# Adapter rows of a LoRA feed-forward layer: gathered by GpSimd into SBUF instead of staged through DRAM, and a reordered opening

## The diff under test

The DRAM buffers `b_sel` and `bd_sel` are gone. GpSimd computes row numbers from the adapters' numbers and gathers, four times for each tile, 128 rows of 1 KB of `b_gu` into SBUF, already in the four groups of partitions; `bd_raw` is gathered by four more after the loop. The host lays out A features first, so SyncE loads it in eight blocks of 128 partitions x 512 bytes straight into `a_raw`, and the eight transposes, as well as the eleven for the down projection's A rows, are gone; GpSimd loads and splits those between its gathers. The first weights are issued by ScalarE and GpSimd, tile 1's come in four pieces, and the opening's order is now: first half of tiles 0 and 1, second half of tile 0, A products, second half of tile 1, adapter products. The t pieces are copied for two pairs at once.

```diff
-A_BY_POOL = 7
-WARM_UP = 9
+WARM_UP = 10
+AD_LOADS_AFTER = 3
+AD_SPLITS_AFTER = (5, 6, 7, 8)
...
-        b_raw = slots("b_raw", [P, 2, NPAIR, P], F32, 12 * KB)
-        b_st = slots("b_st", [P, 2, NPAIR, P], F32R, 16 * KB)
+        b_raw = slots("b_raw", [P, NPAIR, 2, P], F32, 12 * KB)
+        b_st = slots("b_st", [P, NPAIR, 2, P], F32R, 16 * KB)
...
-        a_nat = at("a_nat", [P, 2, D], F32, st + 16 * KB)
+        a_raw = at("a_raw", [P, BATCH, KD, 2, RANK], F32, st + 16 * KB)
...
-        b_sel = nc.dram_tensor("b_sel", (2, P, FPAD), F32).ap()
-        bd_sel = nc.dram_tensor("bd_sel", (P, D), F32).ap()
...
             for k in range(KD):
                 sp.dma_start(x_raw[:, k, 0:HALF], x_t[:, k, 0:HALF]).then_inc(dma_x0[k], 16)
-                if k == 0:
-                    sp.dma_start(itok_sb[:], itok).then_inc(dma_itok, 16)
-                else:
-                    sp.dma_start(w_raw[0][:, :, k], w_gu[0, :, :, k]).then_inc(dma_w_first[k], 16)
-            sp.wait_ge(dma_itok, 16)
-            for b in range(A_BY_POOL, BATCH):
-                adapter = sp.value_load(itok_sb[0:1, b:b + 1], min_val=0, max_val=ADAPTERS - 1)
-                sp.dma_start(a_nat[RANK * b:RANK * b + RANK], a_gu[bass.ds(adapter, 1)]).then_inc(dma_a_sp, 16)
+            for k in range(KD):
+                sp.dma_start(w_raw[1][:, :, k], w_gu[1, :, :, k]).then_inc(dma_w_first[1][k], 16)
             for k in range(KD):
                 sp.dma_start(x_raw[:, k, HALF:T], x_t[:, k, HALF:T]).then_inc(dma_x1[k], 16)
-            sp.dma_start(const_sb[:], consts).then_inc(dma_const, 16)
-            sp.dma_start(w_raw[1][:], w_gu[1]).then_inc(dma_w[1], 16)
+            sp.wait_ge(dma_itok, 16)
             for b in range(BATCH):
                 adapter = sp.value_load(itok_sb[0:1, b:b + 1], min_val=0, max_val=ADAPTERS - 1)
-                sp.dma_start(b_sel[:, RANK * b:RANK * b + RANK], b_gu[bass.ds(adapter, 1)]).then_inc(dma_bsel, 16)
-            def load_b(cols, slot):
-                for q in range(4):
-                    src = b_sel.rearrange("m (p r) f -> r (m p) f", p=NPAIR)[:, :, cols]
-                    dst = b_raw[slot][32 * q:32 * q + 32].rearrange("r m p f -> r (m p) f")
-                    sp.dma_start(dst, src).then_inc(dma_b[slot], 16)
-            sp.wait_ge(dma_bsel, 16 * BATCH)
-            load_b(slice(0, P), 0)
-            load_b(slice(P, 2 * P), 1)
+                sp.dma_start(a_raw[:, b].rearrange("q k m r -> q (k m r)"),
+                             a_gu[bass.ds(adapter, 1)]).then_inc(dma_a, 16)
+            sp.dma_start(const_sb[:], consts).then_inc(dma_const, 16)
...
-                sp.wait_ge(b_hi, f - 1)
-                sp.wait_ge(b_lo, 2 * f - 2)
-                load_b(bass.ds(f * P, P), slot)
...
-            sp.wait_ge(dma_bdsel, 16 * BATCH)
-            for q in range(4):
-                sp.dma_start(bd_raw[32 * q:32 * q + 32], bd_sel.rearrange("(p r) o -> r p o", p=NPAIR)).then_inc(dma_bd, 16)
...
-            pool.dma_start(w_raw[0][:, :, 0], w_gu[0, :, :, 0]).then_inc(dma_w_first[0], 16)
-            pool.wait_ge(dma_itok, 16)
-            adapters = []
-            for b in range(BATCH):
-                adapters.append(pool.value_load(itok_sb[0:1, b:b + 1], min_val=0, max_val=ADAPTERS - 1))
-                if b >= A_BY_POOL:
-                    continue
-                pool.dma_start(a_nat[RANK * b:RANK * b + RANK], a_gu[bass.ds(adapters[b], 1)]).then_inc(dma_a, 16)
-            for b in range(BATCH):
-                pool.dma_start(ad_nat[RANK * b:RANK * b + RANK], a_dn[bass.ds(adapters[b], 1)]).then_inc(dma_ad, 16)
-            for b in range(BATCH):
-                pool.dma_start(bd_sel[RANK * b:RANK * b + RANK], b_dn[bass.ds(adapters[b], 1)]).then_inc(dma_bdsel, 16)
+            for k in range(2, KD):
+                pool.dma_start(w_raw[0][:, :, k], w_gu[0, :, :, k]).then_inc(dma_w_first[0][k], 16)
+            pool.dma_start(itok_sb[:], itok).then_inc(dma_itok, 16)
+            pool.dma_start(itok_own[:], itok_rows).then_inc(dma_rows, 16)
+            pool.dma_start(row_sb[:], row_base).then_inc(dma_rows, 16)
+            pool.wait_ge(dma_rows, 32)
+            nc.gpsimd.tensor_scalar(itok_first[:], itok_own[:], RANK, None, ALU.mult).then_inc(row_step, 1)
+            pool.wait_ge(row_step, 1)
+            nc.gpsimd.tensor_tensor(row_of[:], row_sb[:], itok_first[:].unsqueeze(1).broadcast_to([P, FT, NPAIR]),
+                                    ALU.add).then_inc(row_step, 1)
+            pool.wait_ge(row_step, 2)
+            def load_b(f):
+                for p in range(NPAIR):
+                    nc.gpsimd.indirect_dma_start(
+                        b_raw[f % 2][:, p].rearrange("q m f -> q (m f)"), None, b_gu,
+                        bass.IndirectOffsetOnAxis(ap=row_of[:, f, p:p + 1], axis=0)).then_inc(dma_b[f % 2], 16)
+            def load_ad():
+                pool.wait_ge(dma_itok, 16)
+                for b in range(BATCH):
+                    adapter = pool.value_load(itok_sb[0:1, b:b + 1], min_val=0, max_val=ADAPTERS - 1)
+                    pool.dma_start(ad_raw[:, b].rearrange("q f r -> q (f r)"),
+                                   a_dn[bass.ds(adapter, 1)]).then_inc(dma_ad, 16)
+            def split_ad(b):
+                own = ad_st[:].rearrange("q (f p) c r -> q f p c r", p=NPAIR)[:, :, b // 2]
+                nc.gpsimd.tensor_copy(own[:, :, 0:3, ranks(b)],
+                                      ad_raw[:, b].unsqueeze(2).broadcast_to([P, FT, 3, RANK])).then_inc(ad_hi, 1)
+                pool.wait_ge(ad_hi, b + 1)
+                nc.gpsimd.tensor_tensor(own[:, :, 3, ranks(b)], ad_raw[:, b],
+                                        own[:, :, 0, ranks(b)].bitcast(F32), ALU.subtract).then_inc(ad_lo, 1)
+            pool.wait_ge(dma_x1[KD - 1], 16)
+            load_b(0)
+            load_b(1)
+            for f in range(2, FT):
+                pool.wait_ge(b_hi, f - 1)
+                pool.wait_ge(b_lo, 2 * f - 2)
+                load_b(f)
+                if f == AD_LOADS_AFTER:
+                    load_ad()
+                if f == AD_SPLITS_AFTER[0]:
+                    pool.wait_ge(dma_ad, 16 * BATCH)
+                if f in AD_SPLITS_AFTER:
+                    for b in range(2):
+                        split_ad(2 * AD_SPLITS_AFTER.index(f) + b)
+            pool.wait_ge(up_ready, 2 * FT)
+            for p in range(NPAIR):
+                nc.gpsimd.indirect_dma_start(
+                    bd_raw[:, p], None, b_dn,
+                    bass.IndirectOffsetOnAxis(ap=row_of[:, 0, p:p + 1], axis=0)).then_inc(dma_bd, 16)
...
+            for k in range(2):
+                act_e.dma_start(w_raw[0][:, :, k], w_gu[0, :, :, k]).then_inc(dma_w_first[0][k], 16)
             act_e.wait_ge(warm_set, 1)
             nc.scalar.activation(warm[:, P:P + 1], warm[:, 0:1], ACT.Silu)
+            def w_first_high(u, k):
+                act_e.wait_ge(dma_w_first[u][k], 16)
+                copy(w_hl[u][:, 0, :, k], w_raw[u][:, :, k]).then_inc(w_hi, 1)
             for k in range(KD):
                 x_high(k, 0)
-                act_e.wait_ge(dma_w_first[k], 16)
-                copy(w_hl[0][:, 0, :, k], w_raw[0][:, :, k]).then_inc(w_hi, 1)
+                w_first_high(0, k)
+            for k in range(KD):
+                w_first_high(1, k)
             for k in range(KD):
                 x_high(k, 1)
-            split_w(1, 1, 1)
+            act_e.wait_ge(dma_a, 16 * BATCH)
             for m in range(2):
-                act_e.wait_ge(a_tr, KD * (m + 1))
-                copy(a_st[:, :, m, 0, :], ps[:, 4 + m].rearrange("p (n c) -> p n c", c=32)).then_inc(a_hi, 1)
-            for p in range(NPAIR):
-                act_e.wait_ge(t_masked, p + 1)
-                copy(t_st[0:64, p, 0], t_raw[0:64, p]).then_inc(t_hi, 1)
-                copy(t_st[64:128, p, 1], t_raw[64:128, p]).then_inc(t_hi, 1)
-                copy(t_st[64:96, p, 0], t_raw[0:32, p]).then_inc(t_hi, 1)
-                copy(t_st[0:32, p, 1], t_raw[64:96, p]).then_inc(t_hi, 1)
+                for par in range(2):
+                    copy(a_part(a_st, m, 0, par), a_own(m, par)).then_inc(a_hi, 1)
             split_b(0, 0, 1)
+            for g in range(2):
+                two = slice(2 * g, 2 * g + 2)
+                act_e.wait_ge(t_masked, 2 * g + 2)
+                copy(t_st[0:64, two, 0], t_raw[0:64, two]).then_inc(t_hi, 1)
+                copy(t_st[64:128, two, 1], t_raw[64:128, two]).then_inc(t_hi, 1)
+                copy(t_st[64:96, two, 0], t_raw[0:32, two]).then_inc(t_hi, 1)
+                copy(t_st[0:32, two, 1], t_raw[64:96, two]).then_inc(t_hi, 1)
             split_b(1, 1, 1)
...
-                act_e.wait_ge(ad_tr, 4 * g + n)
-                copy(ad_st[:, 16 * g:16 * g + 4 * n, 0:3, :],
-                     rows3(ps[:, 4 + g, 0:n * P].rearrange("p (n c) -> p n c", c=32))).then_inc(ad_hi, 1)
...
-            w_low(1, 1)
             for m in range(2):
```

(170 more changed lines are left out.)

18 lines of the change are left out of this document (6 added, 12 removed).

## The program it belongs to

```python
def lora_add(base, inp, A, B):                      # SCALE = 0.5
    Ab, Bb = A[0][lora_indices], B[0][lora_indices] # rows of the chosen adapter
    t = einsum('bri,bni->bnr', Ab, inp)
    return base + einsum('bor,bnr->bno', Bb, t) * SCALE
gate = lora_add(x @ W_gate.T, x, A_gate, B_gate)    # W: 1376 x 512
up   = lora_add(x @ W_up.T, x, A_up, B_up)
act  = silu(gate) * up
down = lora_add(act @ W_down.T, act, A_down, B_down)
x = x + (down @ W.T + bias + 8 weighted LoRA terms)  # folded into W
c = per sequence: x @ (W1.T + coeff * sign(mask)) + b
x = x + routed 64 experts of rank 16 on c, top 16 gates
```

## Where the time went without the edit

| | |
|---|---|
| median of three runs | 396.89 us (396.65 to 399.26) |
| profiled execution, from first to last instruction (span; it has no other time of its own) | 396.2 us |
| TensorE busy | 366.1 us, 92% |
| VectorE, ScalarE, GpSimd busy | 197.7, 146.8, 89.9 us |
| TensorE busy in 40 to 60 us / 60 to 100 us | 7.19 of 20 / 40.00 of 40 us |
| granted clock, mean over the span | 0.969 |
| landing of the one A block that SyncE loads, by the view of DMA issues | 4.0 us |
| one steady tile (adapter products at 147.57 and 159.49 us) | 11.9 us |
| matmul of 512 columns, from start to start, at the slow and at the fast pace | 0.43 and 0.23 us |

### One profiled run, no edit

The page is one execution under the profiler, slowest core; times in us unless marked ns, Lnnn a source line. Parts: engine busy times, 40 slices in busy tenths (PEclk is TensorE's granted clock), DMA queues, the critical chain, the costliest instruction groups (busy, mean ns, idle before and its releaser), DMA issues.

```text
span 396.2 us, 4843 instructions
## 1 busy us (share of the span) xinstructions
PE 366.1 (92%) x1713; PEld 305.5 (77%) x1713; DVE 197.7 (50%) x292; ACT 146.8 (37%) x198; POOL 89.9 (23%) x52
## 2 busy tenths in 40 slices
PE   8797069999999999999999999998689999999996
PEld 6585058888888888899888888886568888888885
DVE  4352046743454433565445525569968887541011
ACT  5343045542343332544555346236425244311100
POOL 3620000000000000000537272098913125202200
PEclk9989559999999999999999999999999999999999
DMA  7911387433331100374751620901004201301111
GB/s 220 272 70 54 98 213 141 117 96 106 106 106 65 41 0 13 147 185 162 319 165 45 193 113 29 395 2 53 0 2 156 58 22 39 99 2 52 53 53 53
DMA packets 24947, 40.77 MB, mean 103 GB/s; under 512 B 2722, under 2 KB 15010, under 8 KB 23618
## 3 DMA queue, kind: packets, MB, share of 16 engines
q1 hardware_dynamic: 24146, 38.98, 31.2%
q0 software_dynamic: 784, 1.57, 1.6%
HBM read 38.44 MB, written 3.80 MB: 107 GB/s over the span
## 4 chain that ended last, share of the span: by engine, by line
PE 83%; SPq 6%; DMA 6%; issue 2%; ACT 1%; DVE 1%; ACTq 0%
PE ps L868 25%; PE ps L869 25%; PE ps L870 25%; DMA b_sel<-b_gu 5%; PE ps L993 3%; PE ps L887 3%; SPq L243 2%; SPq L244 1%; PE ps L1085 1%; DMA b_raw<-b_sel 1%; SPq L251 1%; ACT xs_hl L398 1%; SPq L229 0%; PE ps L1030 0%; SPq L233 0%
## 5 line engine op out<-in xcount | busy, mean ns | idle before, releaser
L371 POOL TENSOR_TENSOR wc_raw<-wc_raw,w_raw 128x2048 f32<-128x2048 f32 x8 | 37.4, 4682 | 207.7 <-ACT wc_raw L491 207.7
L868 PE MATMUL ps<-x_hl,w_hl 128*128 128x512 f32 x176 | 71.5, 406 | 0.9 <-DVE w_hl L613 0.8
L869 PE MATMUL ps<-x_hl,w_hl 128*128 128x512 f32 x176 | 70.6, 401 | 0.0
L870 PE MATMUL ps<-x_hl,w_hl 128*128 128x512 f32 x176 | 70.0, 398 | 0.0
L868 PEld LDWEIGHTS ps<-x_hl,w_hl 128*128 128x128 f32 x176 | 34.3, 195 | 8.2 <-ACT w_hl L398 1.0
L870 PEld LDWEIGHTS ps<-x_hl,w_hl 128*128 128x128 f32 x176 | 34.2, 194 | 7.7
L869 PEld LDWEIGHTS ps<-x_hl,w_hl 128*128 128x128 f32 x176 | 34.4, 195 | 5.6
L868 PE MATMUL ps<-act,wd_hl 128*128 128x512 f32 x88 | 34.3, 390 | 0.0
L869 PE MATMUL ps<-act,wd_hl 128*128 128x512 f32 x88 | 34.3, 390 | 0.0
L870 PE MATMUL ps<-act,wd_hl 128*128 128x512 f32 x88 | 34.2, 389 | 0.0
L398 ACT ACTIVATE act<-glu 128x512 f32 (+1 forms) x22 | 13.9, 632 | 52.7 <-DVE glu L635 52.7
(11 more groups left out here) (125 smaller groups left out, 662.8 us busy)
## 6 DMA issues: line engine op xcount, KB each, us to landing
wc_raw<-mask_w SPq DMA_DIRECT2D x8, 1024.0 KB, 6.5
b_raw<-b_sel SPq DMA_DIRECT2D x44, 128.0 KB, 3.4
w_raw<-w_gu SPq DMA_DIRECT2D x10, 512.0 KB, 3.5
wd_raw<-w_dn SPq DMA_DIRECT2D x11, 256.0 KB, 2.7
x_raw<-x_t SPq DMA_DIRECT2D x8, 256.0 KB, 4.4
w_raw<-w_t SPq DMA_DIRECT2D x2, 1024.0 KB, 6.0
x<-x_t SPq DMA_DIRECT2D x2, 1024.0 KB, 6.1
am_raw<-a_moe SPq DMA_DIRECT2D x8, 256.0 KB, 2.6
```

The costliest lines, as they stand in the source:

```text
L371: nc.gpsimd.tensor_tensor(wc[:], wc[:], w1_raw[:], ALU.add).then_inc(wc_added, 1)
L868: nc.tensor.matmul(out, w_high, m_high, start=start, stop=False)
L869: nc.tensor.matmul(out, w_high, m_low, start=False, stop=False)
L870: return nc.tensor.matmul(out, w_low, m_high, start=False, stop=stop)
```

## Timing with the edit

The kernel now needs 5.2% less time.

The changed kernel takes 379.61 us (median of four runs: 378.78, 380.44, 380.61 and 374.42) against 396.77 us for the kernel before (four runs): 17.2 us less. The ratio, 0.948 with a 95% interval of 0.941 to 0.956, is that of the fast runs alone, and the runs of 380.44 and 380.61 us, over 1.5% above the fastest, count as slow. The profiled execution took 378.78 us, with a span of 377.1 us; before, the span was 396.2 us.

A forecast was written before the change was run, and what follows sets the result against it. TensorE bounds the kernel nearly everywhere, but the opening hangs on copying B rows into DRAM. 396.9 - 18.4 (tile 2 earlier) - 1.2 (transposes gone) = 377 us, in 8 cases of 10 between 371 and 384.

The forecast's parts named there:

- The total and the start of tile 2: Whole kernel and opening: 377 us in total; tile 2 starts at 43 us, 18.4 us earlier than before.
- a forecast wait and slow restart of 6 us: Opening: TensorE waits some 4 us for the A blocks and loses 2 by a restart at half pace.
- the A blocks: Opening: SyncE issues eight from about 7.5 us at 1.8 us each; landed, copied and subtracted by 28 us.
- The two other branches: Opening: 371 us if A blocks come at 1.2 us each; nearer 385 if they land as slowly as B copies.
- The wait ahead of tile 2: End of opening: less work covers the split of tile 2 and the first SiLU; 2 to 3 us new waiting.
- The transposes at the end of the loop: End of the loop: eleven transposes, 1.36 us, go away; the sum takes off 1.2 us.
- The strongest way to the other side: Loop: GpSimd gathers at 4 us each add 4 us in each of some nine tiles, giving 413 us.
- only when the gathers are over: Opening, A products: theory G's simple form, that the signal for VectorE's masked product comes only after the run of gathers.
- The sum of traffic alone: Opening, A products: theory D, that total DMA traffic at 20 to 28 us holds VectorE's first masked product.

## Looking back

### Why the prediction was right, and which of its steps were not

The main cause of the gain is that TensorE no longer waits for the B rows' detour through DRAM. Eight copies into DRAM took 14.58 us to issue and 20.75 us to land behind the last, and left TensorE idle for 15.43 us and at half pace until about 60.7 us. With the B rows gathered straight into SBUF, and nothing else changed, the kernel took 383.32 us instead of 397.19: 13.9 of the whole change's 17.2 us (by the ratios, 3.6 of 5.2 per cent). With the detour put back into the changed kernel it took 404.59 us. The other 3 to 4 us come with the rest of the change (the spans are 380.9 and 377.1 us). Tile 2 starts 1.7 us earlier than with the gathers alone (43.37 against 45.05): the new opening splits tile 0's B rows early and frees their slot for tile 2's at 23.9 us instead of 35.4, for which TensorE had waited 3.35 us. From tile 2 to the end it takes another 2.1 us less.

- **The total and the start of tile 2.** The forecast was 377 us, with tile 2 at 43 us. Measured were 379.61 us, and 43.37 us in the trace. The range of 371 to 384 us and the direction held. But that tile 2 came within 0.4 us is luck: a forecast wait and slow restart of 6 us did not come, and 5.45 us of idle time and some 1.7 us of half pace that nobody forecast stood elsewhere.
- **The step that failed: the A blocks.** The forecast let SyncE issue eight A blocks from 7.5 us on at 1.8 us each, the price of the copies of B rows, gave the last 4.0 us to land, and concluded that TensorE would wait for them 4 us and restart at half pace for 2 more. They were issued from 9.86 us on in 8.07 us, 1.0 us each; ScalarE began to copy them at 19.89 us, 2 us after the last issue, and all their parts were ready at 21.79 us. TensorE came to need them at 22.8. That wait did not exist. The copies of B rows were the wrong row to price them from (1.8 to 1.9 us each, also in the new opening), and the one A block that SyncE loaded in the kernel before, 0.35 us, would have been too low.
- **What stood in its place, unforeseen.** TensorE idled 5.45 us in the middle of the A products. The granted clock fell to 1.2 GHz in that time, and the next 4.0 us of work ran at half pace: sixteen products took 3.78 us instead of 2.07. The changed kernel keeps only two PSUM banks for these products, where the one before had four, so TensorE needs VectorE's masking of the first before it can make the third; the forecast had no term for that. The masking started at 29.84 us although the matmuls were done by 24. It is not the late load of the mask: with the mask loaded ahead of the A blocks it lay ready at about 14 us, and the gap was 5.61 us and the time 380.14 us. It is tied to the gathers of tile 2: with those alone held back until the first masked product, the idle time fell to 1.38 us, tile 2 started at 37.12 us, and the time was 373.89 us.
- **The two other branches.** The forecast had said 371 us if the A blocks came at 1.2 us each, since nothing would then wait for them. They came at 1.0 us, nothing waited for them, and the time was still 8.6 us above that; the gap is worth 5 to 6 us of it. Its 385 us for a landing as slow as that of the B copies doesn't follow from its own sum: 20.75 us instead of 4.0 would add 16.75 us, which makes some 394. That case did not arise: the A blocks landed some 2 us after the last issue.
- **The wait ahead of tile 2.** Forecast 2 to 3 us, measured 1.71 us, for the first SiLU, behind ScalarE's splits for tile 2 (copies of 1.06 and 1.04 us). Mechanism right, size a little high.
- **The transposes at the end of the loop.** The forecast took 1.2 us off for the eleven that are gone. From tile 2 to the end the change takes 333.7 us instead of 334.8, 1.1 us less. Three other kernels without the transposes take 333.7, 333.8 and 333.7 there (staged again, mask early, weights held), and the one with the gathers alone, which keeps them, 335.9. No run took away the transposes alone.
- **The strongest way to the other side** needed gathers of 4 us each. They take 0.95 us and start 1.25 us apart for the most part, so four of them fill 5 us of a tile of 11.9 us, and from 43.4 to 170 us, through the loop, TensorE is busy for 126.6 of 126.6 us.
- **How sure the last microseconds are.** The changed kernel's four runs go from 374.42 to 380.61 us, and the interval of its ratio (0.941 to 0.956) overlaps that of the kernel with tile 2's gathers held (0.936 to 0.948). One run of the changed kernel may have had little of the gap; that isn't shown. Firmer is the kernel with the mask early, whose trace has the same gap: its four runs took 379.35 to 380.80 us, and its interval (0.954 to 0.959) lies clear of 0.936 to 0.948. So the gap is worth some 5 to 6 us.
- **What stays open.** Why VectorE gets to the masked products up to 6 us after the matmuls ended is not settled. Holding the weights of tiles 2 and 3 until the first masked product turned one gap into three short ones (0.89, 1.60 and 0.77 us) and gave 378.19 us, so traffic has a part in it. But "only when the gathers are over" is refuted by that run. "The sum of traffic alone" does not fit either: with tile 2's gathers held, 389 GB/s moved around the first masked product and the gap was 1.38 us, and with the mask early the wait went on for some 4 us at 120 GB/s.

### What to carry to other kernels

In this kernel, data-dependent rows that are wanted in another layout were better gathered straight to their partitions than staged through DRAM, because the first use comes early: the program waits for all eight copies before the first tile reads its share. A staging copy cut by tiles, or issued earlier, was not tried. Ask of each reordering what it makes come free earlier or later, a slot above all. All of the change but the gathers lost 7.4 us here, the gathers alone gained 13.9, and together they gained 17.2. Issue prefetches for a later tile only once the short chain that feeds the current work is through, but early enough for the queue behind them. With the gathers of one tile held, this kernel took 373.89 us, with those of two tiles 379.43, against 379.61 with none held.

### What the runs showed of the hardware that was not expected

- A gather of 128 rows of 1 KB by GpSimd: 0.95 us for most of their rows in the profile (1.02 us on average over the 44 in the changed kernel), 1.25 us from start to start; 1.8 to 3 us from the end of the fourth to ScalarE's copy.
- An engine can see another's work late. With the mask loaded early, at about 14 us, VectorE started a product at 29.98 us, 6 us after TensorE's matmuls for it had ended and with no earlier work of its own left. In the kernel with the gathers alone, the second masked product started at 26.39 us, about 3 us after its matmuls, although TensorE had gone on to the next products without a pause. The profile puts such time down to "issue", to "remote" or to TensorE; its cause is open.
- In the changed kernel the granted clock fell to 1.2 GHz after 2.6 us of idle time (24.9 to 27.5 us) and stayed there until 34.3 us, 4.0 us after TensorE had work again. With an idle time of 1.38 us in the same place it did not fall. But one idle time does not tell: in the kernel with the gathers alone it fell at about 36.4 us, after waits of 1.40 and 0.29 us with 1.18 us of work between them, and with the weights held at about 27.7 us, after a wait of 0.89 us and 0.8 us into one of 1.60. With the mask early it fell only some 5 us into the idle time, at about 29.9 us, and stayed until about 36.7.
